# A selective scan on eight cores: pairs of states added on GpSimd before TensorE sums them, other states turned, diagonals built on ScalarE

## What was changed

Seven states stay turned, but they are 1, 4, 6, 9, 11, 13 and 14 now. For two pairs of plain neighbours, 2 and 3 and 7 and 8, GpSimd adds the first state's multiplied tile to the second's, and TensorE sums the pair with one product instead of two. ScalarE builds all seven diagonals, each in two parts. The C columns come from transposes of the projected rows that are already in SBUF, not from a second product with the weights. The gate's two operations of 128x1024 become four of 128x512 that stand between the drives. The bank of the first norm transpose is another one, and the first convolution tap of the first token half stands after the layer norm's second half.

```diff
--- before.py
+++ after.py
...
         UN = NS * HALVES
+        ROWS = P - RANK
         NSC, NDC, NBR = 8, 2, 8
-        TURNED = (1, 3, 5, 7, 9, 11, 13)
+        TURNED = (1, 4, 6, 9, 11, 13, 14)
+        ADDED = (2, 7)
+        ADD_LAG = 4
         PLAIN = tuple(n for n in range(NS) if n not in TURNED)
-        ACT_DIAGS = 3
-        DIAG_AT = {4 * k + 3 + part: (k, part) for k in range(ACT_DIAGS) for part in range(2)}
-        DIAG_AFTER = {10: 3, 14: 4, 18: 5, 22: 6}
-        Z_SILU_AFTER = 26
+        DIAG_AT = {HALVES * n + 1 + part: (k, part) for k, n in enumerate(TURNED) for part in range(2)}
+        Z_SILU_AFTER = {14: (0, 0), 17: (0, 1), 23: (1, 0), 25: (1, 1)}
...
-        MAMBA_BANK = {("m_norm", 0): 2, ("m_norm", 1): 3, ("m_dbl", 0): 1, ("m_dbl", 1): 2, ("m_cols", 0): 0, ("m_dt", 0): EB, ("m_dt", 1): EB + 1,
+        MAMBA_BANK = {("m_norm", 0): 4, ("m_norm", 1): 3, ("m_dbl", 0): 1, ("m_dbl", 1): 2, ("m_cols", 0): 0, ("m_dt", 0): EB, ("m_dt", 1): EB + 1,
...
             if v >= NSC:
-                eng.wait_ge(sem("summed"), v - NSC + 1)
+                if (v - NSC) // HALVES in ADDED:
+                    eng.wait_ge(sem("added"), steps_in(v - NSC, ADDED) + 1)
+                else:
+                    eng.wait_ge(sem("summed"), sums_to(v - NSC))
...
+        def steps_in(v, states):
+
+            return sum(HALVES for n in states if n < v // HALVES) + (v % HALVES if v // HALVES in states else 0)
+
         def turned_steps(v):
 
-            return sum(HALVES for n in TURNED if n < v // HALVES) + (v % HALVES if v // HALVES in TURNED else 0)
+            return steps_in(v, TURNED)
+
+        def sums_to(v):
+
+            return v + 1 - steps_in(v, ADDED)
...
-                def state_diagonal(k):
-
-                    pool.tensor_tensor(
-                        mb["C_diag"][:, k],
-                        ident[:, :].rearrange("p (j c) -> p j c", j=1).broadcast_to([P, J, P]),
-                        mb["C_cols"][:, :, TURNED[k]:TURNED[k] + 1].broadcast_to([P, J, P]),
-                        ALU.mult).then_inc(sem("C_diag_pool"), 1)
+                def add_states(u, v):
+
+                    pool.wait_ge(sem("read"), v + 1 - turned_steps(v))
+                    place = mb["scan"][:, v % NSC, :]
+                    pool.tensor_tensor(place, place, mb["scan"][:, u % NSC, :], ALU.add).then_inc(sem("added"), 1)
+
+                def silu_of_z(h, part):
+
+                    zs, tanh = mb["zs"][:, h, :], mb["y"][:, h, :]
+                    if part == 0:
+                        wait_taken(pool, "m_xz", HALVES + h, 0)
+                        pool.tensor_tensor(tanh, tanh, zs, ALU.mult).then_inc(sem("z_times_tanh"), 1)
+                    else:
+                        pool.wait_ge(sem("z_times_tanh"), h + 1)
+                        pool.tensor_tensor(zs, zs, tanh, ALU.add).then_inc(sem("z_silu"), 1)
...
@@ -632,15 +652,10 @@
                                 for v in range(UN):
                                     if v not in DVE_DRIVES:
                                         drive(pool, v, sem("drive_pool"))
-                                    if v in DIAG_AFTER:
-                                        wait_taken(pool, "m_cols", 0, 0)
-                                        state_diagonal(DIAG_AFTER[v])
-                                    if v == Z_SILU_AFTER:
-                                        wait_taken(pool, "m_xz", 2, 0)
-                                        wait_taken(pool, "m_xz", 3, 0)
-                                        pool.tensor_tensor(mb["y"], mb["y"], mb["zs"], ALU.mult).then_inc(sem("z_times_tanh"), 1)
-                                        pool.wait_ge(sem("z_times_tanh"), 1)
-                                        pool.tensor_tensor(mb["zs"], mb["zs"], mb["y"], ALU.add).then_inc(sem("z_silu"), 1)
+                                    if (v - ADD_LAG) // HALVES - 1 in ADDED:
+                                        add_states(v - ADD_LAG - HALVES, v - ADD_LAG)
+                                    if v in Z_SILU_AFTER:
+                                        silu_of_z(*Z_SILU_AFTER[v])
...
                     elif what == "m_cols":
+                        pe.wait_ge(sem("dt_low"), 2)
                         for j in range(J):
-                            for h in range(HALVES):
-                                ins = pe.matmul(bank[:, j * NS:(j + 1) * NS], mb["conv"][:, h, j * P:(j + 1) * P],
-                                                w_x[:, h, RANK + NS:XD], start=(h == 0), stop=(h == HALVES - 1))
+                            ins = pe.transpose(bank[:, j * ROWS:(j + 1) * ROWS], mb["dbl"][RANK:, j * P:(j + 1) * P],
+                                               ident[RANK:, RANK:])
...
@@ -951,11 +966,7 @@
                     c = turned_steps(v)
                     n, h = divmod(v, HALVES)
                     pe.wait_ge(sem("stateT"), c + 1)
-                    k = TURNED.index(n)
-                    if k < ACT_DIAGS:
-                        pe.wait_ge(sem("C_diag_act"), 2 * k + 2)
-                    else:
-                        pe.wait_ge(sem("C_diag_pool"), k - ACT_DIAGS + 1)
+                    pe.wait_ge(sem("C_diag"), 2 * TURNED.index(n) + 2)
...
                 def sum_state(v):
                     n, h = divmod(v, HALVES)
-                    pe.wait_ge(sem("read"), v + 1 - turned_steps(v))
+                    if n - 1 in ADDED:
+                        pe.wait_ge(sem("added"), steps_in(v - HALVES, ADDED) + 1)
+                    else:
+                        pe.wait_ge(sem("read"), v + 1 - turned_steps(v))
                     pe.matmul(ps[:, YB + h, :], ident[:, :], mb["scan"][:, v % NSC, :], start=False,
                               stop=(n == NS - 1)).then_inc(sem("summed"), 1)
...
                         if n in TURNED:
                             read_turned(v - 1)
                         else:
-                            sum_state(v - 1)
+                            if n not in ADDED:
+                                sum_state(v - 1)
                             if h == 1 and PLAIN.index(n) + 2 < len(PLAIN):
                                 c_row(PLAIN.index(n) + 2)
...
                     if c >= 2:
-                        act.wait_ge(sem("summed"), TURNED[(c - 2) // HALVES] * HALVES + c % HALVES + 1)
+                        act.wait_ge(sem("summed"), sums_to(TURNED[(c - 2) // HALVES] * HALVES + c % HALVES))
...
-                    ins.then_inc(sem("C_diag_act"), 1)
...
                     elif what == "m_cols":
-                        ins = act.activation(mb["C_cols"][:, :, :].rearrange("p j n -> p (j n)"), bank[:, 0:J * NS], ACT.Copy)
+                        ins = act.activation(mb["C_cols"][:, :, :], bank[:, 0:J * ROWS].rearrange(
+                            "p (j n) -> p j n", n=ROWS)[:, :, NS:2 * NS], ACT.Copy)
...
-                    dve.wait_ge(sem("summed"), UN)
-                    dve.wait_ge(sem("z_silu"), 1)
+                    dve.wait_ge(sem("summed"), sums_to(UN - 1))
+                    dve.wait_ge(sem("z_silu"), HALVES)
...
                         else:
-                            if u == M_NORM_AT[1][2]:
-                                conv_tap(0, 0)
...
                             if u == 7:
-                                conv_tap(0, 1)
-                                conv_tap(0, 2)
+                                for k in range(CONV - 1):
+                                    conv_tap(0, k)
                                 silu_of_conv(0, 0)
```

## The program it belongs to

```python
xz = x @ W_in
x_branch, z_branch = jnp.split(xz, 2, axis=-1)
...
x_conv = jax.nn.silu(xc.transpose(0, 2, 1))
x_dbl = x_conv @ W_x
dt_low = x_dbl[..., :DT_RANK]
Bm = x_dbl[..., DT_RANK:DT_RANK + D_STATE]
Cm = x_dbl[..., DT_RANK + D_STATE:]
...
def step(h, inp):
    dt_t, B_t, C_t, x_t = inp
    dA = jnp.exp(dt_t[:, :, None] * A[None])
    h = dA * h + (dt_t * x_t)[:, :, None] * B_t[:, None, :]
    y_t = jnp.sum(h * C_t[:, None, :], axis=-1)
    return (h, y_t)
...
y = y + x_conv * D_param
y = y * jax.nn.silu(z_branch)
return y @ W_out
```

## Baseline

| what | before |
|---|---|
| time, median of 3 runs | 397.61 us (397.2 to 398.26) |
| the profiled execution's own time | 398.03 us |
| its span on the slowest core | 396.3 us |
| PE, DVE, ACT, POOL busy over the span | 91%, 75%, 65%, 24% |
| scan phase, first scan to last sum | 202.03 to 254.75 us |
| granted TensorE clock, 210 to 245, 245 to 250, 250 to 255 us | 1.00, 0.51, 0.81 |

### Profiler output for the unedited kernel

The page is one execution under the profiler, slowest core; times in us unless marked ns, Lnnn a source line. Parts: engine busy times, 40 slices in busy tenths (PEclk is TensorE's granted clock), DMA queues, the critical chain, the costliest instruction groups (busy, mean ns, idle before and its releaser), DMA issues.

```text
span 396.3 us, 9640 instructions; the slowest of 8 cores (393.5 to 396.3 us)
## 1 busy us (share of the span) xinstructions
PE 359.8 (91%) x3730; PEld 252.8 (64%) x3730; DVE 295.9 (75%) x516; ACT 258.7 (65%) x594; POOL 96.6 (24%) x111
## 2 busy tenths in 40 slices
PE   2678887999999999999999997987899999999997
PEld 0357555666776766688656664655566767676687
DVE  4963979876899876544589997679876998867542
ACT  1154327788889998811587754037888899998711
POOL 3121130000000392000059999110000000591000
PEclk9988999999999999999969998799999999999999
DMA  5700000300000000000072300000300000000000
GB/s 126 188 0 2 0 2 2 55 1 2 2 2 2 2 2 2 0 3 2 3 191 79 106 0 2 0 2 1 55 2 2 2 2 2 2 2 2 0 3 28
DMA packets 18668, 8.73 MB, mean 22 GB/s; under 512 B 11632, under 2 KB 17328, under 8 KB 18624
## 3 DMA queue, kind: packets, MB, share of 16 engines
q1 hardware_dynamic: 16624, 7.40, 7.8%
q10 hardware_dynamic: 2000, 0.72, 0.7%
HBM read 7.30 MB, written 0.82 MB: 20 GB/s over the span
## 4 chain that ended last, share of the span: by engine, by line
PE 73%; DVE 12%; issue 6%; ACT 4%; POOL 3%; DMA 1%; SPq 0%; DVEq 0%; ACTq 0%; POOLq 0%
PE ps L718 15%; PE ps L687 14%; PE ps L705 7%; PE ps L732 6%; PE ps L670 5%; PE ps L843 4%; PE ps L816 4%; PE ps L960 3%; PE ps L967 2%; PE ps L849 2%; POOL arena L490 2%; PE ps L914 1%; DMA x_main<-in_L_attn_x_dram 1%; PE ps L783 1%; PE ps L728 1%
## 5 line engine op out<-in xcount | busy, mean ns | idle before, releaser
L1262 DVE TENSOR_REDUCE nmax<-ps 128x2 f32<-128x1024 f32 x64 | 78.2, 1223 | 29.6 <-PE ps L687 29.2
L1043 ACT ACTIVATE prob<-ps,nmax 128x512 f32<-128x512 f32 x128 | 87.6, 694 | 3.0 <-DVE nmax L1262 2.7
L569 POOL TENSOR_TENSOR arena<-chosen_o,token_of 128x512 f32<-128x512 f32 x32 | 32.9, 1073 | 162.9 <-DVE chosen_o L1349 162.9
L687 PE MATMUL ps<-qk 64*128 64x512 f32 x384 | 62.1, 428 | 2.2 <-ACT prob L1043 1.2
L718 PE MATMUL ps<-probT,v_sb 128*64 128x256 f32 x512 | 62.3, 385 | 0.0
L274 DVE COPY probT<-ps 128x512 f32<-128x512 f32 x64 | 43.5, 680 | 6.9 <-PE ps L705 6.9
L705 PEld LDWEIGHTS ps<-ident,prob 64*128 64x128 f32 x1024 | 41.5, 138 | 11.2 <-issue 3.1
L687 PEld LDWEIGHTS ps<-qk 64*128 64x128 f32 x384 | 31.1, 184 | 27.3 <-issue 12.6
L1209 ACT ACTIVATE probT<-ps 128x512 f32<-128x512 f32 x64 | 38.6, 603 | 13.7 <-PE ps L705 13.6
L718 PEld LDWEIGHTS ps<-probT,v_sb 128*64 128x64 f32 x512 | 34.3, 136 | 15.9 <-issue 0.3
L705 PE MATMUL ps<-ident,prob 64*128 64x64 f32 x1024 | 42.4, 222 | 0.7 <-issue 0.7
(11 more groups left out here) (216 smaller groups left out, 586.1 us busy)
## 6 DMA issues: line engine op xcount, KB each, us to landing
region_c<-rows_d SPq DMA_DIRECT2D x6, 512.0 KB, 5.7
region_c<-in_L_ffn_Wq_dram SPq DMA_DIRECT2D x1, 512.0 KB, 12.5
region_c<-in_L_ffn_Wk_dram SPq DMA_DIRECT2D x1, 512.0 KB, 13.7
gates_d<-gate_o SPq DMA_DIRECT2D x2, 256.0 KB, 3.1
chosen_o<-gates_d SPq DMA_DIRECT2D x2, 256.0 KB, 4.3
region_c<-rows_d SPq DMA_DIRECT2D x2, 256.0 KB, 5.9
x_main<-in_L_attn_x_dram SPq DMA_DIRECT2D x2, 128.0 KB, 3.5
region_c<-in_L_ffn_Wv_dram ACTq DMA_DIRECT2D x1, 256.0 KB, 7.2
```

What stands on the lines that cost most here:

```text
L569: pool.tensor_tensor(diag_o[:, b * GB:(b + 1) * GB, o], per_token.rearrange("p g (t e) -> p g t e", t=1).broadcast_to([P, GB, TM, E]), tok ...
L687: ins = pe.matmul(ps[:, SB + 2 * w % 4 + o, :], qk[o * DH:(o + 1) * DH, p % 2, 0, l, j * P:(j + 1) * P], qk[o * DH:(o + 1) * DH, p % 2, 1, ...
L1043: act.activation(prob[:, v % NB, :], ps[:, SB + v % 4, :], ACT.Exp, bias=nmax[:, p, j, o:o + 1], accum_out=den[:, p, j, o:o + 1]).then_inc ...
L1262: dve.tensor_reduce(nmax[:, p, j, :], ps[:, SB + 2 * w % 4:SB + 2 * w % 4 + 2, :], X, ALU.max, negate=True).then_inc(sem("row_max"), 1)
```

## A guess before measuring

The prediction took GpSimd to bound the scan phase. Its terms, +1.0 + 0.8 - 0.7 - 1.5 + 0.8, summed to +0.4 us, with a forecast of 398.0 us, 8 times in 10 between 395.7 and 400.6.

## Measured

New time over old: 1.0033, so close to no change.

The changed kernel takes 399.34 us (median of 20 runs, 398.15 to 400.79) and the kernel before 398.23 us (20 runs beside it, median). The ratio is 1.0033, interval 1.0020 to 1.0047: slower by a third of a per cent, 1.1 us by the medians and 1.3 by the ratio.

What follows compares the result with a forecast made beforehand.

Steps and rivals of the forecast that it cites:

- The four terms: GpSimd's chain +1.0 us, last scan's delay by ScalarE +0.8, lead-in -0.7, TensorE's tail -1.5 and +0.8.
- GpSimd bounds the phase: Scan phase: GpSimd, with 31 of 32 drives, four diagonals and the gate, has no idle time of its own.
- an addition costs as much as a drive: GpSimd in the scan phase: four additions priced like drives, 4 x 1.24 = 5.0 us.
- GpSimd's chain longer by 1.0 us: Ahead of drive 31: four diagonals off (about 4.0 us), four additions on (5.0 us), gate cost unchanged; +1.0 us.
- Splitting the two wide operations: Gate on GpSimd: four parts spread VectorE's 2.83 us wait without removing it, since the sum of GpSimd's work stays.
- ScalarE delays the last scan by 0.8 us: End of scan phase: a ScalarE step with decay, half diagonal and copy takes 1.9 us against GpSimd's 1.24; +0.8 us.
- The lead-in gives 0.7 us: Before the scans: convolution tap no longer precedes the layer norm's second half, and a bank frees earlier; about -0.7 us.
- the tail of TensorE: Last sums: keeping full clock regains about 1.5 us, most of it lost again to four turned steps in a row (0.8).
- the four turned steps in a row: End of scan phase, states 13 and 14 both turned: TensorE loses 0.8 us of its clock gain.
- The clock's term: TensorE's tail: if it keeps its full clock there, it regains about 1.5 us.
- The danger that I named: Waits for added states lower TensorE's clock; turned steps at the end cost some 3 us more, near 401 us; no chance given.

## Looking back

### Why the prediction was right in its range, and where its sum was wrong

The main cause: in the scan phase GpSimd sets the pace, and the change gives it more to do. Four additions take 5.1 us where four diagonals took 4.2, four gate parts 5.2 where two took 4.7, and with a 0.4 us wait for VectorE its stretch from the first drive to the last grew from 46.9 to 48.4 us (busy times overlap a little, so that they add up to somewhat more). Between first drive and last sum the kernel became 1.6 us longer with it, 52.6 to 54.2 us. Without the additions the kernel took 396.6 us (0.9949 of the kernel before, against 1.0033 with them). With four useless additions of the same size on GpSimd, for which nobody waits, it took 398.7 us (1.0022). So GpSimd's time alone explains 0.73 of the 0.84 points; the remaining 0.11 is inside the intervals. The traces say the same. Some cores of every execution have a granted clock near 0.5 just after the start of the phase, and most of these are about 1 us longer; on the other cores, the like cores of what follows, the time from first drive to last sum is 50.3 us without the additions, 54.2 with them and 54.1 with the useless ones.

The forecast was 398.0 us, 8 times in 10 between 395.7 and 400.6, with slower as the likeliest outcome at 0.38. Measured were 399.34 us, inside the range, and slower by 0.33%. The sum was +0.4 us and the profiled core shows +1.2 (254.75 to 255.96 us at the last sum). The four terms were off by +0.5, -0.6, +0.3 and +0.6 us, so that one error cancelled part of the others, and that the sum came as near as 0.8 us is in part luck. Term by term:

- That GpSimd bounds the phase, and that an addition costs as much as a drive (1.24 us): right. The additions take 1.27 us each, 1.23 from start to start. The Trainium skill, in "GPSIMD Engine Reference", section 4.1, says that GpSimd is about twice as slow as VectorE in elementwise operations with two inputs; the trace agrees, with 1.28 us for a drive on GpSimd against 0.69 us for the one drive that VectorE makes.
- GpSimd's chain longer by 1.0 us: it is 1.5, mainly since the first addition waits 0.4 us for the product that it adds, and nothing was allowed for that.
- Splitting the two wide operations that form the gate spreads VectorE's long wait but doesn't remove it: right as long as the additions are there. The wait of 2.83 us became 0.63, 1.11 and 1.20 us between 234 and 241 us, and some shorter ones.
- ScalarE delays the last scan by 0.8 us: mis-sized. The last scan starts 1.23 us after the end of the last drive, but it did so by 1.07 us in the kernel before as well (250.10 against 249.03), so the term is 0.2. The delay itself is there: VectorE waits 0.27 and 0.45 us for the decays of the last two scans. But it is no longer as far behind GpSimd when it reaches them, and so most of the delay doesn't move the end.
- The lead-in gives 0.7 us: the second norm transpose does start 0.7 us earlier (190.18 for 190.91 us), but the first scan only 0.4 us (201.66 for 202.03). What took the rest back isn't known.
- The largest miss is the tail of TensorE: I gave it 1.5 us for the clock and took 0.8 us back for the four turned steps in a row, 0.7 us in sum. The clock did stay at its upper level from 240 us on (1.00, where it was 0.51 and 0.81), and next to nothing came of it: the last sum ends 2.2 us after VectorE's last multiplication, as it did with 2.3 before. The clock's term was too large, and the other right. With the additions left out and the old list of turned states, at full clock, the stretch is 1.44 us on all eight cores instead of 2.26, so the clock gives back 0.8; with the new list it is 2.20 on all eight, so the four turned steps take 0.8. What ran at the lower clock gave way to turned products that come late, because each waits for its transpose, a copy behind a decay and half a diagonal on ScalarE, and the turned step before it.

The terms as measured are -0.4 + 1.5 + 0.2 - 0.1 = +1.2 us: start, GpSimd, last scan, and the stretch from the last scan to the last sum (4.65 before, 4.59 after).

The danger that I named, that the waits for the added tiles bring TensorE's clock down, happened at another place and cost nothing that can be measured. With the 4.50 us wait the granted clock falls to 0.50, from 232 to 238 us (means of 0.63 in 230 to 235 us and 0.68 in 235 to 240), and two matmuls of a sum take 2.07 us instead of 1.02. The Trainium skill, in "TensorE: Matmul & The Clock Gate", part 1, says that the clock has only two rates, 1.2 and 2.4 GHz; the trace agrees, with 0.50 in each of those six microseconds, and 1.00 up to 231 us and from 239 us on. With the useless additions the clock stays at 1.00 there, and first drive to last sum takes 54.1 us for 54.2. With the second pair's sum moved back by one step and the clock as low, TensorE no longer held up ScalarE's decays, and the kernel took 399.3 us (1.0027, interval 1.0011 to 1.0043): VectorE waited for GpSimd's drives in place of the decays. The waits had lain beneath GpSimd's chain: from first drive to last sum that kernel takes 54.0 us on like cores.

In the sum, four diagonals off GpSimd and four additions on it stood as one term of 1.0 us. It hid two large effects that nearly cancel. With neither the additions nor the new list of turned states, the kernel took 394.1 us, 0.9887 of the kernel before: ScalarE builds the diagonals beside its other work, GpSimd's stretch is 43.1 us (202.07 to 245.16), and VectorE runs almost without a wait. The new list costs 2.5 us of that (0.9949), and the additions 3.3 us more (1.0033). A gain of 1.1% and two losses of 0.6% and 0.8% make the third of a per cent that was measured. By first drive to last sum, on like cores, it is 3.8 us less, then 1.5 and 3.9 us more, which makes the 1.6 us. The additions need plain neighbours, 2 and 3 and 7 and 8, where 3 and 7 had been turned; so some change of the list comes with them, and part of its 1.5 us belongs to their price. How much wasn't measured.

### What to carry to other kernels

When work moves among engines, add up each engine's whole stretch up to the last item that others need, not its busy share over the span: GpSimd was busy for 25% of the span and still set this phase. TensorE had nothing to give the kernel with four sums less (3.4 us of its work), because it wasn't what the phase waited for, while the engine that took them over was. Split a change that touches three engines and time its parts, for a part that helps can hide two that don't; and to tell an engine's occupied time from the waits behind it, put in work of the same size that nobody waits for. Compare like cores: the profile of the slowest core of one kernel can hold a delay that the slowest core of the other doesn't have. Here 1.0 of the 2.7 us between the two kernels without additions was such a delay.

### What I hadn't expected

- Taking a wait from TensorE by moving both pairs' sums back, by one and by three steps, gave GpSimd new waits of 0.4 to 0.7 us on six cores through the ring of eight tiles, and the kernel stayed at 1.0036. Each place that was released later became a wait of the drive that needed it next.
- TensorE stood 4.50 us behind a sum that waited for an added tile, while the transposes of the next turned state, which come later in its program, had their input 2.2 us before that wait ended: moved ahead of the sum, they began at 230.84 us in place of 234.85.
- Without the additions, which seven of the states are turned moves the kernel by 0.6%, and first drive to last sum by 1.5 us on every core, with as many instructions of each kind.
- In each of these kernels one to three of the eight cores have a granted clock of 0.50 to 0.54 from 3 to 8 us after the first drive, where the others have 0.66 to 0.81. In all but the kernel before, those cores take 0.5 to 2.1 us longer from first drive to last sum. Why it is these cores isn't known.
- VectorE's scans kept 1.11 to 1.14 us to the next start and GpSimd's operations 1.23 us beside them. The Trainium skill, in "GPSIMD Engine Reference", section 8, says that the two contend for SBUF when VectorE has two inputs there; each scan here has one input in PSUM, and the trace shows no such cost: in the kernel before every drive took 1.26 to 1.29 us, also those in the 2.83 us in which VectorE stood idle.
